# A causal mask moved from TensorE's mask products to eight more contraction rows and a select of GpSimd

## The diff under test

The stacks of keys and queries grow from 115 to 123 rows. In the new rows a key that lies in a later core's block than this one holds a one in the row of its tile, and a query column holds a very large negative number in the row of its tile; the constants come in by five loads at the start. The own 32 x 32 triangle is cleared after the exponential, by a select of GpSimd on 32 partitions x 128 columns of `probs`. Head 0, and the last two tiles of head 7, keep the product.

```diff
+STACKL = STACKM + SEQ // P
+def hidden_by_pe(n, t):
+    return n == 0 or n == NKV - 1 and t >= ST - 2
...
+            sp.wait_ge(const_set, 2)
+            sp.dma_start(k_stack[STACKM:STACKL, :, :].bitcast(F32), k_later.to_broadcast([ST, NKV, SEQ // 2])
+                         ).then_inc(later_in, 16)
+            for s in range(SLOTS):
+                sp.dma_start(q_stack[s][STACKM:STACKL, :].bitcast(F32), q_tiles).then_inc(later_in, 16)
...
+            def clear(n, t):
+
+                if hidden_by_pe(n, t):
+                    return
+                j = step_of(t)
+                own = probs_of(n, j, t)[0:GR, 0:GCOLS].rearrange("p (h r) -> p h r", r=GR)
+                pool.wait_ge(ring_read, RING_AT["exp", n, FIRST_UNIT[j]] + 1)
+                pool.affine_select(out=own, in_=own, compare_op=ALU.is_ge, fill=0.0, base=0, pattern=[[0, GH], [1, GR]],
+                                   channel_multiplier=-1).then_inc(cleared, 1)
...
             for n in range(NKV):
+                clear(n, 0)
+                clear(n, 1)
                 if n + 1 < NKV:
                     split_neg_max(n + 1)
                 if n >= 2 and n % 2 == 0:
                     join_sums(n // 2 - 1)
+                clear(n, 2)
                 if n >= 2 and n % 2 == 0:
                     normalise_pair(n // 2 - 1)
+                for t in range(3, ST):
+                    clear(n, t)
                 for i in DOWN_AT.get(n, ()):
                     split_down(i)
...
-                    mm = pe.matmul(ring_ps[i % ERING][:, at:at + cols], k_stack[0:STACKM, n, t * P:(t + 1) * P],
-                                   q_stack[s][0:STACKM, q0:q0 + cols], start=True, stop=not diagonal)
-                    if diagonal:
+                    by_product = diagonal and hidden_by_pe(n, t)
+                    rows = STACKL if diagonal and not by_product else STACKM
+                    mm = pe.matmul(ring_ps[i % ERING][:, at:at + cols], k_stack[0:rows, n, t * P:(t + 1) * P],
+                                   q_stack[s][0:rows, q0:q0 + cols], start=True, stop=not by_product)
+                    if by_product:
                         mm = pe.matmul(ring_ps[i % ERING][:, at:at + GCOLS], ident16[:, :], hidden[:, :], start=False, stop=True)
...
                 pe.wait_ge(ring_read, RING_AT["exp", n, LAST_UNIT[j]] + 1)
+                if not hidden_by_pe(n, tiles[-1]):
+                    pe.wait_ge(cleared, cleared_count(n, tiles[-1]))
```

More of the change, by code:

```diff
@@ L54 @@
 PAIR_OF_ONES = float(np.array([0x3F803F80], np.uint32).view(np.float32)[0])
+PAIR_OF_NEGS = float(np.array([0xFF62FF62], np.uint32).view(np.float32)[0])
 DVE_TILES = (1, 3, 5, 7)
@@ L118 @@
 RING_AT = {what: i for i, what in enumerate(RING)}
+FIRST_UNIT = {j: min(e for e in range(NU) if UNITS[e][0] == j) for j in range(NS)}
 LAST_UNIT = {j: max(e for e in range(NU) if UNITS[e][0] == j) for j in range(NS)}
@@ L122, with step_of, cleared_count @@
 MAX_AFTER = {0: [(1, 3)], 1: [(1, 2), (1, 1)], 2: [(1, 0)], 3: [(2, 7)], 4: [(2, 6)], 6: [(2, 5)], 8: [(2, 4)]}
+def hidden_by_pe(n, t):
+    return n == 0 or n == NKV - 1 and t >= ST - 2
+def step_of(t):
+    return min(t, NS - 1)
+def cleared_count(n, t):
+    return sum(not hidden_by_pe(m, u) for m in range(n + 1) for u in range(ST) if (m, u) <= (n, t))
 def max_at(n, g):
@@ L144, in max_room, with build @@
     return 0
-def build(nc, x_keys, x_own, wqkv_t, wo_t, wgu_t, wd_t, cos_t, sin_t, masks, v_rows, out):
+def build(nc, x_keys, x_own, wqkv_t, wo_t, wgu_t, wd_t, cos_t, sin_t, masks, v_rows, k_later, q_tiles, out):
     with ExitStack() as ctx:
@@ L246, in build @@
         masks_in = sem("masks_in")
+        later_in = sem("later_in")
+        cleared = sem("cleared")
         const_set = sem("const_set")
@@ L1211, in exp_scores @@
                     pe.wait_ge(neg_in[s], neg_count(n))
+                if n == 1 and e == 0:
+                    pe.wait_ge(later_in, 16 * (1 + SLOTS))
                 at = 0
@@ L1386, in core_tables @@
     masks = np.stack([later.T, later]).astype(np.float32)
+    tile_of = np.eye(ST, dtype=np.float32)[:, None, :, None]
+    after = (place >= GR * (c + 1)).astype(np.float32)[::2]
+    k_later = (tile_of * after).reshape(ST, 1, SEQ // 2) * np.float32(PAIR_OF_ONES)
+    q_tiles = (tile_of * np.ones(GCOLS // 2, np.float32)).reshape(ST, COLS // 2) * np.float32(PAIR_OF_NEGS)
     return (order, np.ascontiguousarray(np.tile(cos_t, (NKV, 1))), np.ascontiguousarray(np.tile(sin_t, (NKV, 1))),
-            np.ascontiguousarray(masks))
+            np.ascontiguousarray(masks), np.ascontiguousarray(k_later), np.ascontiguousarray(q_tiles))
 def kernel(L0_attn_hidden_states, L0_attn_Wq, L0_attn_Wk, L0_attn_Wv, L0_attn_Wo, L0_ffn_w_gate, L0_ffn_w_up,
@@ L1420 @@
         b, c = core // SHARE, core % SHARE
-        order, cos_t, sin_t, masks = core_tables(c)
+        order, cos_t, sin_t, masks, k_later, q_tiles = core_tables(c)
         own_tokens = np.ascontiguousarray(x[b].reshape(ST, SHARE, GR, HID)[:, c].reshape(OWN, HID))
         arrays = {"x_keys": np.ascontiguousarray(x[b][order]), "x_own": own_tokens, **shared,
-                  "cos_t": cos_t, "sin_t": sin_t, "masks": masks, "v_rows": v_rows}
+                  "cos_t": cos_t, "sin_t": sin_t, "masks": masks, "v_rows": v_rows,
+                  "k_later": k_later, "q_tiles": q_tiles}
         in_maps.append({f"in_{name}": a for name, a in arrays.items()})
```

## What the kernel has to compute

```
logits = jnp.einsum('bhqd,bhkd->bhqk', q, k) * scale
logits = jnp.where(causal[None, None], logits, jnp.finfo(logits.dtype).min)
attn = jax.nn.softmax(logits, axis=-1)
out = jnp.einsum('bhqk,bhkd->bhqd', attn, v)
```

## The kernel as it stood

| what | value |
|---|---|
| time, median of 3 runs | 175.17 us (174.39 to 175.28) |
| the profiled execution | 173.89 us |
| span of its slowest core | 172.1 us |
| busy in the span: PE, VectorE (DVE), ScalarE (ACT), GpSimd (POOL) | 159.4, 115.2, 93.7, 61.7 us |
| PE busy in 59-69, 69-79, 79-89, 89-99, 99-109 us | 9.81, 9.73, 9.89, 9.73, 9.23 of 10 us |
| DVE busy in the same stretches | 8.31, 8.95, 9.14, 6.25, 9.11 of 10 us |
| granted clock of PE in all of them | 1.00 |
| mask products (L1218) | 64, first at 45.1, last at 112.3 us |

### One profiled run, no edit

The page is one execution under the profiler, slowest core; times in us unless marked ns, Lnnn a source line. Parts: engine busy times, 40 slices in busy tenths (PEclk is TensorE's granted clock), DMA queues, the critical chain, the costliest instruction groups (busy, mean ns, idle before and its releaser), DMA issues.

```text
span 172.1 us, 3939 instructions; the slowest of 8 cores (170.6 to 172.1 us)
## 1 busy us (share of the span) xinstructions
PE 159.4 (93%) x1451; PEld 117.2 (68%) x1451; DVE 115.2 (67%) x273; ACT 93.7 (54%) x203; POOL 61.7 (36%) x109
## 2 busy tenths in 40 slices
PE   6969999979779999999999998998999999999992
PEld 6958999658336454545454534546899999999991
DVE  5587688495895969987997489287355555564111
ACT  3368625533576958678785939753664444431111
POOL 8990040035760205120531355410006666665400
PEclk9999999999999999999999999999999999999999
DMA  5999402475937341564577307671013510000003
GB/s 144 218 292 342 135 0 93 137 173 148 182 77 209 94 140 52 171 202 110 201 215 232 110 26 220 171 210 53 0 18 109 160 37 0 4 0 0 0 0 122
DMA packets 11684, 20.69 MB, mean 120 GB/s; under 512 B 2530, under 2 KB 5090, under 8 KB 11538
## 3 DMA queue, kind: packets, MB, share of 16 engines
q1 hardware_dynamic: 11666, 20.46, 41.9%
HBM read 18.32 MB, written 2.10 MB: 119 GB/s over the span
## 4 chain that ended last, share of the span: by engine, by line
PE 78%; issue 7%; DVE 6%; DMA 4%; ACT 3%; SPq 1%; DVEq 0%; ACTq 0%
PE banks L1347 18%; PE banks L1238 10%; PE banks L1359 9%; PE banks L1215 8%; PE banks L1173 7%; PE banks L1255 4%; PE banks L1130 4%; PE banks L1086 4%; DMA x_in<-in_x_keys 4%; PE banks L1098 3%; DVE masked L908 2%; PE banks L1218 2%; PE banks L1078 2%; PE banks L1244 1%; DVE stats L817 1%
## 5 line engine op out<-in xcount | busy, mean ns | idle before, releaser
L908 DVE CUSTOM_DVE_ANT_0 masked<-banks,mask 128x1024 bf16<-128x1024 f32 (+3 forms) x64 | 45.8, 752 | 12.4 <-PE banks L1173 12.0
L684 ACT ACTIVATE probs<-banks 128x512 f32<-128x512 f32 (+3 forms) x88 | 40.4, 527 | 16.9 <-PE banks L1218 15.1
L1215 PE MATMUL banks<-q_stack,k_stack 115*128 115x512 bf16 (+1 forms) x96 | 28.6, 330 | 0.9 <-ACT probs L684 0.8
L1173 PE MATMUL banks<-k_stack,q_stack 112*128 112x512 bf16 (+1 forms) x96 | 24.7, 326 | 4.3 <-DVE maxima L908 4.0
L1347 PE MATMUL banks<-xn_hi,up_hi 128*128 128x256 f32 (+1 forms) x88 | 24.9, 283 | 0.4 <-DVE xn_lo L1044 0.4
L1347 PE MATMUL banks<-xn_hi,up_lo 128*128 128x256 f32 (+1 forms) x88 | 24.9, 283 | 0.0
L1347 PE MATMUL banks<-xn_lo,up_hi 128*128 128x256 f32 (+1 forms) x88 | 24.9, 282 | 0.0
L562 POOL CAST wd_hi<-wd_raw 128x512 fp32r<-128x512 f32 (+1 forms) x8 | 9.7, 1209 | 27.5 <-PE banks L1359 27.5
L1238 PE MATMUL banks<-probs,v_all 128*32 128x256 f32 (+7 forms) x448 | 18.1, 291 | 0.0
L1215 PEld LDWEIGHTS banks<-q_stack,k_stack 115*128 115x128 bf16 x96 | 9.2, 97 | 12.3 <-ACT probs L684 5.9
L564 POOL TENSOR_TENSOR wd_lo<-wd_raw,wd_hi 128x512 fp32r<-128x512 f32 (+1 forms) x11 | 15.6, 1420 | 5.6 <-ACT wd_hi L729 4.9
(11 more groups left out here) (134 smaller groups left out, 296.3 us busy)
## 6 DMA issues: line engine op xcount, KB each, us to landing
up_raw<-in_wgu_t SPq DMA_DIRECT2D x10, 512.0 KB, 6.2
wd_raw<-in_wd_t SPq DMA_DIRECT2D x10, 256.0 KB, 3.7
x_in<-in_x_keys SPq DMA_DIRECT2D x8, 256.0 KB, 7.3
q_rows<-q_rows_dram SPq DMA_DIRECT2D x8, 192.0 KB, 3.9
k_stack<-k_rows_dram SPq DMA_DIRECT2D x6, 192.0 KB, 4.1
w_in<-in_wqkv_t SPq DMA_DIRECT2D x1, 1024.0 KB, 13.8
wo_in<-in_wo_t SPq DMA_DIRECT2D x4, 256.0 KB, 3.2
k_rows_dram<-k_parts SPq DMA_DIRECT2D x2, 384.0 KB, 3.4
```

Of the source, the lines that this page charges most:

```text
L684: act.activation(probs[:, (NS * n + j) % PRING, at:at + cols], ring_ps[i % ERING][:, 0:cols], ACT.Exp, scale=SCALE).then_inc(ring_read, 1)
L908: dve.tensor_tensor_reduce(masked[:, i % MRING, 0:w], max_ps[:, b0:b0 + w], mask[:, SEQ - w:], 1.0, NEG, ALU.add, ALU.max, maxima[:, n % 2 ...
L1173: mm = pe.matmul(max_ps[:, b0 + k0:b0 + k1], q_stack[s][0:STACK, g * GCOLS:(g + 1) * GCOLS], k_stack[0:STACK, n, k0:k1], start=True, stop= ...
L1215: mm = pe.matmul(ring_ps[i % ERING][:, at:at + cols], k_stack[0:STACKM, n, t * P:(t + 1) * P], q_stack[s][0:STACKM, q0:q0 + cols], start=T ...
```

## On the chip

Run time went up by 7.5%.

The changed kernel took 188.01 us (median of 5, 187.71 to 188.72), the kernel before 175.17 us: a ratio of 1.0749, interval 1.0703 to 1.0794, or 12.8 us slower. The forecast was 177.5 us. The profiled execution took 188.4 us; the slowest of its cores is shown here.

What follows compares the result with a forecast made beforehand. PE was taken to bound the kernel between 59 and 112 us; 4.2 us of stalls, less some 1.8 us kept of the 3.2 us saved, made it 2.4 us slower: 177.5 us, range 175.6 to 179.2.

Steps and rivals of the forecast that it cites:

- The direction: Whole kernel: forecast 2.4 us slower; chances slower 0.81, same 0.10, faster 0.09.
- the main place: Heads 2, 4 and 6: PE's values of tile 3 wait for GpSimd's select behind the normalisation; 4.2 us of stalls in all.
- In head 2 the stand: Head 2: tile 3 reached near 70.1 us but ready near 72.9, so PE stands about 2.8 us.
- The stand of head 4: Head 4: looks like head 2, but VectorE, some 90% busy, closes the loop between stalls; adds about 1.1 us, not 2.8.
- The sum: Whole kernel: 4.2 us of stalls less some 1.8 us kept of the saving, 2.4 us slower, 177.5 us.
- The gain of 1.8 us: PE: 54 dropped products at 0.06 us save at most 3.2 us; some 1.8 kept outside the stretch VectorE closes.
- Head 6 was taken at 0.3 us: Head 6: no maxima stand before the reciprocals, so the stall was taken as 0.3 us.
- The rival of the prediction: VectorE and GpSimd move forward, stalls under 1 us each, all 3.2 us saved, near 174 us; chance of faster 0.09.

## Looking back

### Why the prediction was wrong in size

**The direction and the main place were right.** The prediction said that PE's values of tile 3 would stand behind a select that GpSimd can only run after normalising the pair before, in heads 2, 4 and 6. This is the main cause of the measured outcome: with that normalisation alone moved behind the selects, the kernel took 177.5 us, 3.1 above the kernel before beside it, where the changed kernel was 12.8 above its own: some 10 of the 12.8 us. In head 2 the stand was put at 2.8 us; it was 3.15. The size was wrong in four terms, and none of them alone makes up the 10.5 us between 177.5 and 188.0. By the heads of the profiled core (from ScalarE's copy of one head's value sums to the next) heads 1 to 6 lost 0.32, 5.38, 0.45, 3.48, 0.17 and 2.07 us, 11.87 in all; the forecast had 2.8, 1.1 and 0.3 in heads 2, 4 and 6, and a gain of 1.8 over all.

**The stand of head 4 was mis-sized, and that step failed.** The prediction let it add only 1.1 us, on the ground that VectorE, some 90% busy, closes the loop from one stand to the next. It does not. VectorE is fed by PE, and stood 3.06 us in head 2 and 2.20 us in head 4 waiting for scores while PE waited for GpSimd: of the 10 us from 69 to 79 us it was busy 6.25, where it had been busy 8.95 before. A busy share of 90% was no reserve of work that could go on. In head 4 PE stood 3.00 us, nearly as long as in head 2, and the head took 11.33 us against 7.85 before, 3.5 us more, at a granted clock of 1.00, on the profiled core.

**The clock was left out.** The sum took PE's work after a stand at full speed. After the stand of 3.2 us in head 2 the granted clock was 0.56 for 6.8 us, and that head took 13.24 us against 7.86 before. With 45 idle products put in front of the wait in heads 2 and 4 the clock stayed full on all cores and the kernel took 185.4 us, 10.9 above the kernel before beside it instead of 12.8, so this part was about 2 us. The Trainium skill, "TensorE: Matmul & The Clock Gate", Part 1, states that a gate sets PE's clock by how busy PE has been recently, with 1.2 and 2.4 GHz as its two states. The trace agrees, with a granted 0.50 and 1.00.

**The gain of 1.8 us was not there.** The prediction took 54 products at 0.06 us and kept over half of the 3.2 us. With the selects and PE's waits for them left out the kernel took 173.2 us against 174.5: 1.3 us is all that the dropped products, net of the added rows and loads, are worth here, and the changed kernel did not even get that. A second chain had been missed: GpSimd's split of the next head's maxima stood behind the selects of tiles 0 and 1, and the product with which PE turns these maxima waited up to 0.5 us a head for it. Head 1, which has no normalisation, so took 8.13 us against 7.81. With the split moved ahead alone, head 1 fell to 7.56 us; the kernel took 186.75 us, a gain that its whole time does not tell from noise.

**Head 6 was taken at 0.3 us.** It took 11.52 us against 9.45, with the normalisation in its way and with slow selects: 9 of them took 0.72 us each on average between 114 and 124 us, against 0.31 before that, while VectorE was splitting weights. With the normalisation and the split both moved, head 6 still took 10.67 us and the kernel 178.2; with the mask products kept in heads 6 and 7 besides, the head took 9.46 us and the kernel 175.2, as the kernel before. The price of a select was read off a quiet stretch, and held in heads 1 to 5 only. The Trainium skill, "GPSIMD Engine Reference", section 8, Key points, states that GpSimd shares its SBUF interfaces with VectorE and contends with two-port modes and with instructions of two SBUF inputs. For the subtractions of two SBUF tiles the traces agree: selects that began while one ran took 0.61 to 1.31 us, against 0.31 on average beside VectorE's maxima. Those that began while a cast ran took 0.74 or 0.75 us in some cases and 0.30 in others; whether those casts run in a two-port mode no run here shows.

**The rival of the prediction** (the stands shrink as VectorE and GpSimd move forward with a faster PE) did not come about: in the changed kernel no head from 1 to 6 was faster than before.

### What to carry to other kernels

Work given to an idle engine costs what stands ahead of it in that engine's order: ask of every new instruction which wait it sits behind, and of every old one behind it who needs it next. A stand of the bounding engine added in full here, because the other engines are fed by it, whatever their busy share, and part of it cost again in the clock. A duration from a quiet stretch holds only beside the same neighbours.

### What the runs showed that was not expected

- The stand of 3.2 us in head 2 was followed by some 6 us at the lower clock on the profiled core, while the stand of 3.0 us in head 4 of the same core was not (granted 1.00 from 95 to 104 us). Core 0 showed 0.76 from 72 to 76 us and 0.50 from 95 to 98 us. So stands of the same length were followed by the lower clock on one core and not on another.
- GpSimd's work and VectorE's split of weights slow each other. Selects that began while a subtraction of VectorE ran took 0.61 to 1.31 us instead of 0.30, and ended just behind it; a cast of 128x1024 that ran beside a select, the normalisation and GpSimd's subtraction took 2.97 us instead of 0.63. Selects are not needed for this: a cast took 1.76 us in the kernel before, beside GpSimd's subtraction. It was read from the traces, and not tested on its own.
